# Int8 weight rounding in six steps, and the order of values and next scores on TensorE

## What was changed

The rounding of a weight, one piece after tile 22 and one after tile 30, is cut into parts 0 to 5, one after each of the tiles 22 to 27 and 30 to 35. In the slots of batches 1 and 2 the scores for the next batch's maxima move from behind `scores_t` to the end of the slot, behind the values; slot 7 keeps its order, and so does batch 0. VectorE's order in the attention is untouched.

```diff
-            def int8_weights(i):
-
-                dve.wait_ge(ld[("wq", "wp")[i]], 16)
+            def int8_weights(i, part):
+
                 w = (wq_sb, wp_sb)[i]
-                int8_scales(sw[:, i, :], rw[:, i, :], w)
-                quant_int8(qw[:, i], w, wtmp[:], rw[:, i, :]).then_inc(s_wquant, 1)
-                for c in range(KC):
-                    ins = nc.vector.tensor_scalar(dgw[:, i, c, :], ident[:], sw[:, i, c:c + 1], None, ALU.mult)
-                ins.then_inc(s_wquant, 1)
-                dve.wait_ge(s_wquant, 2 * i + 2)
+                if part == 0:
+                    dve.wait_ge(ld[("wq", "wp")[i]], 16)
+                    step(nc.vector.tensor_reduce(sw[:, i, :], w, AX.X, ALU.max, apply_absolute_value=True))
+                if part == 1:
+                    step(nc.vector.tensor_scalar(sw[:, i, :], sw[:, i, :], 1.0 / 127.0, 1e-8, ALU.mult, ALU.max))
+                    step(nc.vector.reciprocal(rw[:, i, :], sw[:, i, :]))
+                if part == 2:
+                    for c in range(KC):
+                        ins = nc.vector.tensor_scalar(wtmp[:, c, :], w[:, c, :], rw[:, i, c:c + 1], ROUND_INT,
+                                                      ALU.mult, ALU.add)
+                    step(ins)
+                if part == 3:
+                    step(nc.vector.tensor_scalar(wtmp[:], wtmp[:], ROUND_INT + 127.0, ROUND_INT - 127.0,
+                                                 ALU.min, ALU.max))
+                if part == 4:
+                    nc.vector.tensor_scalar(qw[:, i], wtmp[:], ROUND_INT, None, ALU.subtract).then_inc(s_wquant, 1)
+                if part == 5:
+                    for c in range(KC):
+                        ins = nc.vector.tensor_scalar(dgw[:, i, c, :], ident[:], sw[:, i, c:c + 1], None, ALU.mult)
+                    ins.then_inc(s_wquant, 1)
+                    dve.wait_ge(s_wquant, 2 * i + 2)
...
-                if i in WEIGHTS_AT:
-                    int8_weights(WEIGHTS_AT.index(i))
+                for w in range(2):
+                    if 0 <= i - WEIGHTS_AT[w] < 6:
+                        int8_weights(w, i - WEIGHTS_AT[w])
...
                     scores_t(b, r)
-                    if b + 1 < B:
+                    if b + 1 < B and (b == 0 or r == HP - 1):
                         scores(b + 1, r)
...
                     if r:
                         values(b, r - 1)
+                    if 0 < b < B - 1 and r < HP - 1:
+                        scores(b + 1, r)
```

## The computation

```python
def qdq(x):                        # int8 fake-quant along the last axis
    s = jnp.maximum(jnp.max(jnp.abs(x), axis=-1, keepdims=True) / 127.0, 1e-08)
    return jnp.clip(jnp.round(x / s), -127.0, 127.0) * s

x = x + jnp.tanh(g_ffn[0]) * L0_ffn(layernorm(x))     # 16 experts, 4 per token, and a shared one
# L1 attention, 16 heads of 16, B = 4 batches of 256 tokens, 256 context rows each
q = qdq(layernorm(x)) @ qdq(wq).T + bq
k, v = jnp.split(cond @ wkv.T + bkv, 2, axis=-1)
attn = softmax(einsum("bnhd,bmhd->bhnm", q, k) / 4.0)
o = einsum("bhnm,bmhd->bnhd", attn, v)
x = x + jnp.tanh(g_xattn[1]) * (qdq(o) @ qdq(wp).T + bp)
x = x + jnp.tanh(g_ffn[1]) * L1_ffn(layernorm(x))     # 8 experts, 1 per token, and a shared one
```

## The kernel as it stood

| | |
|---|---|
| time, median of 3 | 518.43 us (516.85 to 519.59) |
| the profiled execution | 518.28 us, span 516.5 us |
| TensorE busy (PE) | 390.5 us, 76% |
| VectorE busy (DVE) | 297.0 us, 57% |
| ScalarE busy (ACT) | 187.0 us, 36% |
| row maxima, L1377 | 32 x 1220 ns, idle before them 19.3 us |
| values, L1935 | 256 x 387 ns, idle before them 2.4 us |
| chain that ended last | PE 50%, DVE 27%, issue 7%, POOL 6%, DMA 5%, ACT 4% |

### Profiler output for the unedited kernel

The page is one execution under the profiler, slowest core; times in us unless marked ns, Lnnn a source line. Parts: engine busy times, 40 slices in busy tenths (PEclk is TensorE's granted clock), DMA queues, the critical chain, the costliest instruction groups (busy, mean ns, idle before and its releaser), DMA issues.

```text
span 516.5 us, 7305 instructions
## 1 busy us (share of the span) xinstructions
PE 390.5 (76%) x2252; PEld 266.6 (52%) x2252; DVE 297.0 (57%) x810; ACT 187.0 (36%) x376; POOL 173.2 (34%) x249
## 2 busy tenths in 40 slices
PE   2232699669988999822259788888788999999980
PEld 1221457458876888721125444444667555556660
DVE  3999458645566543798774487844876222222243
ACT  1761574614433342110529545556321121112110
POOL 9432453475544505774435202212014000000032
PEclk9955699869999999985557999999889999999995
DMA  7917810045545642332930300112702011111114
GB/s 230 309 54 208 256 56 2 0 103 164 164 129 152 118 122 83 104 102 64 413 123 1 127 38 2 32 32 90 236 11 94 9 48 53 42 42 41 32 54 130
DMA packets 46758, 52.54 MB, mean 102 GB/s; under 512 B 5017, under 2 KB 41633, under 8 KB 46722
## 3 DMA queue, kind: packets, MB, share of 16 engines
q1 hardware_dynamic: 42162, 39.62, 23.7%
q0 software_dynamic: 4560, 12.46, 9.5%
HBM read 38.83 MB, written 13.24 MB: 101 GB/s over the span
## 4 chain that ended last, share of the span: by engine, by line
PE 50%; DVE 27%; issue 7%; POOL 6%; DMA 5%; ACT 4%; POOLq 0%; DVEq 0%
PE ps L2045 10%; PE ps L1578 9%; PE ps L1784 8%; PE ps L2064 5%; DVE mx L1377 4%; PE ps L1800 4%; PE ps L1935 3%; PE ps L1593 2%; POOL y L647 2%; PE ps L1595 2%; PE ps L1594 2%; DVE X L1255 2%; DVE X L1233 1%; PE ps L1709 1%; ACT XN L713 1%
## 5 line engine op out<-in xcount | busy, mean ns | idle before, releaser
L638 POOL DMA_INDIRECT x<-tokens,src_i x47 | 45.2, 962 | 35.0 <-PE ps L1578 29.0
L2045 PE MATMUL ps<-WG,xtT 128*128 x120 | 56.4, 593 | 0.5 <-ACT xtT L955 0.5
L1784 PE MATMUL ps<-W,x0T 128*128 x188 | 50.0, 390 | 1.7 <-issue 1.7
L1377 DVE TENSOR_REDUCE mx<-ps 128x4 f32<-128x1024 f32 x32 | 38.6, 1220 | 19.3 <-PE ps L1892 19.2
L691 POOL DMA_INDIRECT XN<-expert_out,slot_i x8 | 7.9, 988 | 105.6 <-DMA expert_out<-yt 103.5
L1545 DVE TENSOR_TENSOR ht<-QC,ps 128x512 f32<-128x512 f32 x15 | 10.3, 687 | 54.1 <-ACT QC L964 54.1
L919 ACT ACTIVATE PT<-ps 128x1024 f32<-128x1024 f32 x32 | 32.7, 1026 | 22.6 <-PE ps L1914 22.5
L647 POOL DMA_INDIRECT y<-expert_out,slot_i x32 | 31.3, 977 | 27.0 <-DMA expert_out<-y 17.6
L1784 PEld LDWEIGHTS ps<-W,x0T 128*128 128x128 f32 x188 | 36.5, 196 | 7.0 <-issue 2.1
L1935 PE MATMUL ps<-PT,V 128*32 128x256 f32 x256 | 34.3, 387 | 2.4 <-DVE X L1420 1.2
L1314 DVE COPY h0T<-ps 128x128 f32<-128x128 f32 x47 | 13.7, 292 | 33.9 <-PE ps L1578 33.8
(11 more groups left out here) (312 smaller groups left out, 893.9 us busy)
## 6 DMA issues: line engine op xcount, KB each, us to landing
WG<-in_L_ffn_gate_up_proj SPq DMA_DIRECT2D x8, 1024.0 KB, 8.1
W<-in_L_ffn_we SPq DMA_DIRECT2D x48, 128.0 KB, 2.9
expert_out<-y SPq DMA_DIRECT2D x47, 128.0 KB, 1.9
WD<-in_L_ffn_down_proj SPq DMA_DIRECT2D x8, 512.0 KB, 8.3
dispatched<-QXT SPq DMA_DIRECT2D x1, 1920.0 KB, 8.1
xt<-dispatched SPq DMA_DIRECT2D x15, 128.0 KB, 2.2
expert_out<-yt SPq DMA_DIRECT2D x15, 128.0 KB, 1.7
CX<-in_ctx SPq DMA_DIRECT2D x1, 1024.0 KB, 5.6
```

Source lines behind the costliest of these rows:

```text
L638: nc.gpsimd.indirect_dma_start(out=x0[i % XBUF][:], out_offset=None, in_=xn_d.ap(), in_offset=bass.IndirectOffsetOnAxis(ap=src0_i[:, i:i + ...
L1377: nc.vector.tensor_reduce(mx[:, c2, 4 * q:4 * q + 4].rearrange("p (i two) -> p two i", two=2), ps[:, bank:bank + 2, :].rearrange("p a (i m ...
L1784: ins = nc.tensor.matmul(ps[:, i % 2, 0:2 * P], x0T[i % 2][:, k, :], W0[:, e, k, :], start=(k == 0), stop=(k == KC - 1))
L2045: ins = nc.tensor.matmul(ps[:, 2 * (i % 2) + half, :], xtT[i % 2][:, k, :], WG[:, e, k, half * I1:(half + 1) * I1], start=(k == 0), stop=( ...
```

## Timing with the edit

Slower: a run takes 2.6% more time than it did.

The changed kernel takes 531.83 us (median of 6 runs, 530.32 to 534.05) against 517.71 us before (6 runs, 516.07 to 519.59): 1.0259 times, interval 1.0229 to 1.0288. The ratios in this document are estimated from the single runs of both kernels and differ a little from the quotient of the medians (1.0273 here). The profiled execution has a span of 528.6 us instead of 516.5 us.

The account below looks back on a forecast made before the run. TensorE was taken to set the pace in the expert tiles, mostly VectorE in attention batches 1 and 2. The sum was 518.4 - 3.2 + 9.0 = 524.2 us; the forecast was 524.0 us, range 520.3 to 527.3.

Parts of the forecast that it names:

- Steps of the rounding: Expert tiles: cutting the rounding into six parts removes two TensorE stalls (1.45 and 1.59 us) and takes 3.2 us off.
- Batch 1: Attention, batch 1: later scores delay VectorE's maxima, rounding and residual in series, so slot 7 starts 4.4 us late.
- the chain: Attention, slots 1 to 7: late scores delay maxima, rounded output, residual and next maxima in series; slot 7 4.4 us late.
- The late start of slot 1's maxima: Attention, slot 1: the maxima start about 0.9 us later, so the rounding ends near 303.5 instead of 302.60.
- Batch 2: Attention, batch 2: the same chain as in the batch before, by the same steps 4.6 us late.
- The rival: Attention: values fill waits for maxima (2.3 us in both batches), VectorE's queue hides later scores; 512.9 us; faster by over 0.5%: 0.07.

## Looking back

### Why the direction was right and the size was wrong

**The cause.** The change costs time because the next batch's scores now come behind values and behind TensorE's waits for VectorE, and VectorE, which works strictly in the order of its program, idles until they come. VectorE's idle time ahead of the maxima rose from 19.3 to 34.5 us, and the two batches took 60.04 instead of 44.43 us. Five kernels had only a part of the change: the steps of the rounding alone; values first in slots 3 and 5 only; TensorE's waiting pieces moved behind the scores; the old order in slots 0 to 2 of batch 2; the scores first in slots 3 and 5. The two numbers move together in them: with 0.0, 5.7, 9.3, 9.7 and 12.0 us lost in the batches, the idle time ahead of the maxima was 19.2, 25.3, 29.2, 29.4 and 31.4 us. With the transposes of the rounded output (slot 3 of both batches) and the router (slot 2 of batch 2) moved behind the scores, and the values still ahead, some 5.3 us of the loss went. How the rest divides between the length of the values, the waits that stayed ahead of the scores and the clock is only estimated. The order alone makes the kernel about 17 us slower: the steps of the rounding alone took 0.9932 times the kernel before, both together 1.0259 times.

The Trainium skill, "TensorE: Matmul & The Clock Gate", in "Architectural detail: the array is 16× 32×32, not 1× 128×128", says that VectorE's queue is a strict FIFO. The trace agrees: in batch 2 VectorE idled 1.58 us for the scores of slot 1 (until 321.67), although the attention output behind those maxima had its input from 319.25 us on.

**Steps of the rounding: right.** I took 3.2 us off for the two stalls of TensorE of 1.45 and 1.59 us, which the rounding in one piece had caused. The steps alone gained 3.5 us by the ratio, and the expert tiles took 73.9 us instead of 77.6 us. VectorE's idle time of 0.85 us per tile held each part.

**Batch 1: mechanism right, 1.3 us too small.** I had followed the chain of maxima, rounding, residual and maxima through slots 1 to 7 and got 4.4 us; it was 5.73 us. The rounded output held TensorE up for 3.64 us and the residual for 2.22 us, as the chain had it. What I had priced too low is the matmuls behind the long wait: values of 1.71 us instead of 1.06 us, and scores of 0.61 us instead of 0.39 us. Those are rows at the lower of TensorE's two clock levels (1.2 GHz, not 2.4 GHz). I had taken every row behind the new waits at the full level. The granted clock from 298.63 to 302.50 us was 0.56 of full speed. From the values of slot 3 to those of slot 4 TensorE took 3.87 us (298.63 to 302.50) for the pieces that had taken 2.30 us (302.98 to 305.28, clock 1.00): 1.6 us more. The miss is complete by then: the maxima of slot 4 began 4.07 us later after the start of the batch than before (15.86 against 11.79 us), where I had 2.8 us. The late start of slot 1's maxima had gone the other way, 0.6 us instead of 0.9 us.

**Batch 2: the step that failed.** I had said that batch 2 has the same chain and comes out 4.6 us late by the same steps. It came out 9.88 us late, and this is the larger part of the miss (5.3 us). The step took it for granted that nothing else waits in batch 2. It has two waits that batch 1 hasn't: the values of slot 1 wait for VectorE's XL (0.99 us), and the router in slot 2 waits for VectorE's attention output (1.66 us), which in VectorE's queue stands behind maxima that themselves wait for scores that the change put behind the first wait. From the transposes of the maxima to the scores of slot 2 batch 2 took 10.73 us (315.39 to 326.12), against 5.82 us before (314.64 to 320.46): 4.9 us that I hadn't counted. In batch 1 the same stretch took 5.75 us, against 5.71 us before. With the old order back in slots 0 to 2 of batch 2 alone, that batch took 26.85 us instead of 32.73 us and the kernel 1.0132 instead of 1.0259 times the time before; 1.0 us of the 5.88 us is the long VectorE row told of below, which that kernel lacks, and 4.8 us are left. The waits stand in the code of these slots; I had walked the slots of batch 1 one by one and carried the result over to batch 2.

The rest of batch 2, from the scores of slot 2 on, took 22.0 us, against 17.0 us before. Two things are in it that the chain of waits doesn't explain. Just before its end a row of four VectorE instructions took 1.49 us instead of 0.44 us while GpSimd ran an instruction of 1.28 us (346.50 to 347.78), and the transposes of the maxima waited for that row. The kernel before has such a case too (1.30 us instead of 0.42 us), so the comparison with it is off by only some 0.2 us. And the values took 1.93 us twice, at the lower clock. With extra matmuls in TensorE's waits the same part of the batch ran mostly at full clock and took 19.0 us, without the long VectorE row; that leaves some 1.9 us for the clock, an estimate from two traces.

**The rival.** That the values would fill TensorE's waits for the maxima and bring 512.9 us did not happen. TensorE's waits for the maxima in slots 1 and 3 went, but they had been short (0.89, 0.51 and 0.19 us of 2.3 us in both batches); those in slot 7 grew from 0.36 us each to 1.81 and 0.64 us, and the time came back at the waits for the rounded output and the residual.

**The range.** 520.3 to 527.3 us was too narrow, and 531.83 us lies above it. The sum is now: 3.5 us off for the steps, 15.6 us on for the two batches, which gives 529.8 us from 517.7 us. The 2.0 us that are left (0.4%) are outside the two batches; in the profiled execution 1.5 us stand behind batch 2, whose first rows (values of 1.93 us) are at the lower clock. Their cause was not isolated.

**What the clock costs: estimated only.** In the kernel with 10 to 20 extra matmuls in each of five long waits the two batches took 27.26 and 32.75 us, but the granted clock was as low on average (0.86), only elsewhere. So no run has the new order at full clock. By rows of single traces the lower clock took 1.6 us in batch 1 and some 1.9 us in the second part of batch 2, together 3.5 of the 15.6 us. I had put it at nothing.

### What to carry to other kernels

When two in-order engines feed each other, find for every piece that is moved back which engine takes its result next, and what already waits on that engine's queue; a wait of 0.5 us that looks like the thing to fill may be what keeps the other engine fed. Pieces that other engines wait for go ahead of TensorE's own waits, and work that nobody waits for goes into the gaps. Walk each batch of a software pipeline separately, since the first and the middle ones do not carry the same pieces. Cutting a block of VectorE work into pieces that fit the idle time of each tile paid here (3.5 us), and the trace had shown that idle time beforehand. When two traces are compared, look also for single instructions that took longer than their like: one such row was worth 1.0 us here and is no part of the chain of waits.

### What the runs showed of the hardware

TensorE's granted clock fell in stretches that the kernel before passed at 1.00. After the wait of 3.64 us it was still 1.00 when the transposes began (298.30) and 0.50 from 299.0 us on, within the values that took 1.71 us. The second fall came ahead of the wait of 2.06 us: the scores at 326.12 us already took 0.56 instead of 0.39 us, and up to 329.60 us the clock was at 0.50. Before that fall TensorE had waited 1.66 us and run the router's 12 small matmuls and values of 1.06 us. The third came behind the wait of 2.22 us in batch 2, after values of 1.06 us at 338.42 and ahead of values of 1.93 us at 340.42. Behind the wait of the same 2.22 us in batch 1 (307.14) the clock stayed at 1.00. So waits of one size were followed by a fall in one place and by none in another. With the waits partly filled by extra matmuls the clock fell all the same (values of 1.33 us at 298.30, and 0.66 of full clock from 310 to 320 us, where the kernel without fillers had 1.00).

The Trainium skill, "TensorE: Matmul & The Clock Gate", in "HAM oscillation — how this bites in real kernels", tells of a matmul kernel whose clock falls again at each wait for a transfer. The fall right behind the wait of 3.64 us agrees with it; the second one, which came ahead of the wait of 2.06 us, has no such wait right before it. That the idle time itself brings the falls isn't shown here, as the filled waits didn't hold the clock up.

Some VectorE instructions took longer while GpSimd worked. While GpSimd's subtraction of 128x512 elements ran (1.27 to 1.28 us), VectorE's residual took 1.30 instead of 0.42 us in the kernel before, and a group of four small instructions 1.49 instead of 0.44 us in the changed kernel. VectorE's maxima, which read PSUM, took their usual 1.23 us at 335.22 us while the same kind of GpSimd instruction ran (334.98 to 336.25). The kernel with the steps of the rounding alone has the 1.30 us again, and the one with the scores first in slots 3 and 5 has 1.53 instead of 0.41 us in another group of four. In the four other kernels that GpSimd instruction met none of these rows in batches 1 and 2, and all had their usual lengths. What the two engines compete for isn't shown.
